# A fourth score bank, split halves, filler products and single stores at the end of a two-layer transformer kernel

## The diff under test

In steps 62 and 63 the scores go through four banks in turn, the fourth being half of `ps_mx`. For turn 63 ScalarE multiplies both halves of `o_sb` by their masks and GpSimd adds them; VectorE keeps the reciprocals and the division. Ten filler products into `ps_st` stand in steps 65 and 66 (3 at head 12 and 2 at head 13 of step 65, 2 at head 1 and 3 at head 9 of step 66). Turns 62 and 63 are stored one by one, in steps 66 and 67.

```diff
--- before.py
+++ after.py
@@ -34,6 +34,7 @@
 SETUP_ACT = [(-4, 11), (-3, 3)]
 SETUP_STEP = -3
 
+BUSY_LAST = {(65, 12): 3, (65, 13): 2, (66, 1): 2, (66, 9): 3}
 BUSY_FIRST, BUSY_NEXT, BUSY_STEPS = 12, 4, (-2, -1)
 UNROLL = 4
 
@@ -61,7 +62,23 @@
 
 ST_BANK = [0, 1, 2] * 5 + [1]
 
+LAST_BANKS = 4
+
 ST_BEFORE = [max(j for j in range(-H, h) if ST_BANK[j % H] == ST_BANK[h]) for h in range(H)]
+
+
+def st_bank(n, h):
+
+    return ST_BANK[h] if n.has(2) else h % LAST_BANKS
+
+
+def st_before(n, h):
+
+    if n.has(2):
+        return ST_BEFORE[h]
+    if n.has(1) and h < LAST_BANKS:
+        return max((j for j in range(-H, 0) if ST_BANK[j % H] == h), default=None)
+    return h - LAST_BANKS
 
 
 class Step:
@@ -201,6 +218,7 @@
         ctxw = sb("ctxw", [128, 2, T])
         ctxn = sb("ctxn", [128, T])
         one_half = sb("one_half", [128, T])
+        last_halves = sb("last_halves", [128, 2, T])
         merged = sb("merged", [128, T])
         shares = sb("shares", [128, T])
         ctxd = sb("ctxd", [128, 2, T])
@@ -253,6 +271,7 @@
         exp_ok = sem("exp_ok")
         pv_ps = sem("pv_ps")
         o_ok, rinv_ok, ctxw_ok, norm_ok = sem("o_ok"), sem("rinv_ok"), sem("ctxw_ok"), sem("norm_ok")
+        last_halves_ok = sem("last_halves_ok")
         last_in, one_half_ok, merged_ok = sem("last_in"), sem("one_half_ok"), sem("merged_ok")
         sums_ps, shares_ok, direct_ok = sem("sums_ps"), sem("shares_ok"), sem("direct_ok")
         y_ps, xb_ok, x1_ok, x1b_ok = sem("y_ps"), sem("xb_ok"), sem("x1_ok"), sem("x1b_ok")
@@ -264,6 +283,11 @@
         SMALL = {"x1T": (-3, x1T_ok, 0), "mrow": (1, mrow_ok, 0), "k": (5, k_ok, 0), "y": (-2, x1_ok, 0),
                  "xnT": (5, xnT_ok, 1), "q": (5, q_ok, 1), "z": (-3, x2_ok, 1), "v": (2, v_ok, 1)}
         ORDER = [[name for name in SMALL if SMALL[name][2] == bank] for bank in range(2)]
+
+        def st_tile(n, h):
+
+            bank = st_bank(n, h)
+            return ps_st[:, bank] if bank < 3 else ps_mx[:, 1]
 
         def small(name):
 
@@ -354,19 +378,25 @@
                 if job == "sums":
 
 
-                    store = n.c % 2 and n.has(-4)
+                    store = n.c % 2 and n.has(-4) and n.c < LAST
+                    store_one = n.c >= LAST - 1
                     waits = []
                     if n.has(-1) and not n.direct(-1):
 
                         waits += [(rsum_in, 64, -1, 0), (o_ok, 1, 0, 0), (rinv_ok, 1, -1, 0)]
                     if store:
                         waits += [(x2_out, 8, -5, 0), (x2_ok, 1, -3, 0)]
+                    if store_one:
+                        waits += [(x2_ok, 1, -3, 0)]
                     reach_all(sp, n, *waits)
                     if n.has(-1) and not n.direct(-1):
                         for r in range(2):
                             for i in range(2):
                                 sp.dma_start(rs[32 * (2 * r + i):32 * (2 * r + i) + 32, :],
                                              o_sb[16 * (1 - r) + i:128:32, n.ring(-1, 2), r]).then_inc(rsum_in, 16)
+                    if store_one:
+                        view = out.rearrange("t (i p) c -> t p i c", p=128)
+                        sp.dma_start(view[(n.c - 4) % HALF], x2[:, 1, n.c % 2]).then_inc(x2_out, 16)
                     if store:
                         sp.dma_start(pair_of(out if n.second(-4) else mid, n, -5), x2[:, (n.c - 5) // 2 % 2]
                                      ).then_inc(x2_out, 16)
@@ -412,7 +442,7 @@
                 if n.c == 0 and n.i is None:
                     sp.dma_start(packed["pack_third"], io["pack_third"]).then_inc(third_in, 16)
             steps(sp, all_jobs)
-            sp.wait_ge(x2_out, 8 * TURNS)
+            sp.wait_ge(x2_out, 8 * TURNS + 16)
 
         @block.gpsimd
         def _(pool):
@@ -509,6 +539,11 @@
             def all_jobs(n):
                 if n.c == 0 and n.i is None:
                     pool.wait_ge(setup_dve, SETUP_DVE)
+                if n.c == TURNS:
+                    pool.wait_ge(last_halves_ok, 2)
+                    pool.wait_ge(direct_ok, TT)
+                    nc.gpsimd.tensor_tensor(merged[:, :], last_halves[:, 0], last_halves[:, 1], ALU.add
+                                            ).then_inc(merged_ok, 1)
                 for job in (POOL_ORDER if n.c + 1 < TURNS else POOL_LAST):
                     step(n, job)
                 if n.c == FIRST + 1:
@@ -558,7 +593,7 @@
                         act.wait_ge(st_ps, n.lin(16, 0, h + 1))
                         if h % 4 == 0:
                             reach(act, pv_ps, n, 4, -1, u + 1)
-                        nc.scalar.activation(pt[:, u, h % 4], ps_st[:, ST_BANK[h]], ACT.Exp,
+                        nc.scalar.activation(pt[:, u, h % 4], st_tile(n, h), ACT.Exp,
                                              scale=float(D) ** -0.5).then_inc(exp_ok, 1)
                     if h == ACT_AT["xnT"] and n.has(5):
                         reach(act, xnT_ps, n, 1, 6)
@@ -575,6 +610,12 @@
                         reach(act, pv_ps, n, 4, 0)
                         reach(act, norm_ok, n, 1, -2)
                         nc.scalar.activation(o_sb[:, n.ring(-1, 2)], ps_pv[:, :, :], ACT.Copy).then_inc(o_ok, 1)
+                        if n.c == TURNS:
+                            act.wait_ge(last_in, 16)
+                            reach(act, o_ok, n, 1, 0)
+                            for r in range(2):
+                                nc.scalar.activation(last_halves[:, r], o_sb[:, n.ring(-1, 2), r], ACT.Copy,
+                                                     scale=half[:, r:r + 1]).then_inc(last_halves_ok, 1)
                     for (w, lot), at in QK_OUT_AT[n.second(5)].items():
                         if h != at or not n.has(5):
                             continue
@@ -761,16 +802,17 @@
                 reach(dve, o_ok, n, 1, 0)
                 if turn:
                     dve.wait_ge(direct_ok, TT * turn)
-                nc.vector.tensor_scalar(one_half[:, :], o_now[:, 0], half[:, 0:1], None, ALU.mult
-                                        ).then_inc(one_half_ok, 1)
-                dve.wait_ge(one_half_ok, turn + 1)
-                nc.vector.scalar_tensor_tensor(merged[:, :], o_now[:, 1], half[:, 1:2], one_half[:, :],
-                                               ALU.mult, ALU.add).then_inc(merged_ok, 1)
+                if turn == 0:
+                    nc.vector.tensor_scalar(one_half[:, :], o_now[:, 0], half[:, 0:1], None, ALU.mult
+                                            ).then_inc(one_half_ok, 1)
+                    dve.wait_ge(one_half_ok, 1)
+                    nc.vector.scalar_tensor_tensor(merged[:, :], o_now[:, 1], half[:, 1:2], one_half[:, :],
+                                                   ALU.mult, ALU.add).then_inc(merged_ok, 1)
                 dve.wait_ge(sums_ps, turn + 1)
-                dve.wait_ge(merged_ok, turn + 1)
                 for i in range(TT):
                     now = slice(i * 128, i * 128 + 128)
-                    nc.vector.reciprocal(shares[:, now], ps_mx[:, n.ring(-1, 2), 0, now]).then_inc(shares_ok, 1)
+                    nc.vector.reciprocal(shares[:, now], ps_mx[:, 0, 0, now]).then_inc(shares_ok, 1)
+                    dve.wait_ge(merged_ok, turn + 1)
                     dve.wait_ge(shares_ok, TT * turn + i + 1)
                     nc.vector.tensor_tensor(ctxd[:, n.ring(-1, 2), now], merged[:, now], shares[:, now], ALU.mult
                                             ).then_inc(direct_ok, 1)
@@ -815,10 +857,14 @@
 
                 if h == 0:
                     reach(pe, mrows_in, n, 16, 1)
-                reach(pe, exp_ok, n, 16, 0, ST_BEFORE[h] + 1)
+                before = st_before(n, h)
+                if before is None:
+                    pe.wait_ge(mx_ok, 16 * TURNS)
+                else:
+                    reach(pe, exp_ok, n, 16, 0, before + 1)
                 r = n.ring(0, 4)
                 for s in range(TT):
-                    last = mm(ps_st[:, ST_BANK[h], s], ks[0:KALL, r, h, s * 128:s * 128 + 128],
+                    last = mm(st_tile(n, h)[:, s], ks[0:KALL, r, h, s * 128:s * 128 + 128],
                               qs[0:KALL, r, h, :], start=True, stop=True)
                 last.then_inc(st_ps, 1)
 
@@ -857,8 +903,10 @@
                 pe.wait_ge(last_in, 16)
                 pe.wait_ge(mx_ok, 16 * TURNS)
                 reach(pe, o_ok, n, 1, 0)
+                if n.c - 1 > DIRECT:
+                    pe.wait_ge(direct_ok, TT * (n.c - 1 - DIRECT))
                 for r in range(2):
-                    last = mm(ps_mx[:, n.ring(-1, 2), 0], swaps[r], o_sb[:, n.ring(-1, 2), r], start=r == 0, stop=r == 1)
+                    last = mm(ps_mx[:, 0, 0], swaps[r], o_sb[:, n.ring(-1, 2), r], start=r == 0, stop=r == 1)
                 last.then_inc(sums_ps, 1)
 
             def small_product(n, name, pieces):
@@ -946,6 +994,8 @@
                         setup(SETUP_PE.index((n.c, h)))
```

(2 more changed lines are left out.)

## What the kernel has to compute

```python
def attn(x):                       # 16 heads of 8; the first layer turns q and k (rope)
    scores = jnp.einsum('bhtd,bhsd->bhts', q, k) / scale
    attn = jax.nn.softmax(scores, axis=-1)
    out = jnp.einsum('bhts,bhsd->bhtd', attn, v)
    return jnp.einsum('btc,oc->bto', out, Wo) + bo

x = x + attn_a(layernorm(x))
x = x + ffn(layernorm(x))          # x @ W.T + b + x @ (up_aux @ lora_up @ lora_down @ down_aux)
x = x + attn_b(layernorm(x))
x = x + ffn(layernorm(x))
```

## Where the time went without the edit

| | before |
|---|---|
| median of three runs | 995.7 us |
| the profiled execution | 995.66 us, span 993.9 us |
| TensorE (PE) busy | 962.6 us, 97% of the span |
| VectorE (DVE) busy | 845.3 us, 85% |
| ScalarE (ACT) busy | 824.6 us, 83% |
| GpSimd (POOL) busy | 677.6 us, 68% |
| mean granted TensorE clock | 0.988 |
| PE share of the chain that ended last | 78% |

### Its profile

One profiled execution on the slowest core, in us unless ns is written; L12 is line 12 of the kernel. 1 busy time (PEld: TensorE's weight loads), 2 busy tenths in 40 slices (PEclk: granted clock), 3 DMA queues, 4 the chain that ended last, 5 costly groups with the idle time before them and its releaser, 6 DMA issues.

```text
span 993.9 us, 31064 instructions
## 1 busy us (share of the span) xinstructions
PE 962.6 (97%) x9716; PEld 647.5 (65%) x9716; DVE 845.3 (85%) x1901; ACT 824.6 (83%) x1795; POOL 677.6 (68%) x949
## 2 busy tenths in 40 slices
PE   5899999999999999999999999999999999999996
PEld 3666666666666666666666666666666666666654
DVE  6888898998899898888888888888888888888865
ACT  4388888888888888888888888888888888888773
POOL 4768888888888888986565655655655665665343
PEclk7999999999999999999999999999999999999998
DMA  5754565565565555556556556556555655655511
GB/s 157 201 168 132 147 172 149 156 164 153 143 169 158 153 153 166 148 147 168 147 156 169 151 140 171 147 147 173 148 150 164 166 146 152 170 155 130 149 48 43
DMA packets 144855, 149.74 MB, mean 151 GB/s; under 512 B 26346, under 2 KB 126954, under 8 KB 135578
## 3 DMA queue, kind: packets, MB, share of 16 engines
q1 hardware_dynamic: 144770, 148.68, 54.7%
HBM read 112.00 MB, written 34.60 MB: 148 GB/s over the span
## 4 chain that ended last, share of the span: by engine, by line
PE 78%; DMA 9%; SPq 6%; DVE 3%; issue 2%; ACT 1%; POOL 0%; POOLq 0%; DVEq 0%; ACTq 0%
PE ps_st L821 22%; PE ps_pv L851 21%; PE ps_mx L838 19%; DMA rs<-o_sb 4%; PE ps_small L922 3%; PE ps_small L888 3%; PE ps_small L914 2%; PE ps_small L908 2%; PE ps_small L891 2%; DVE mx L687 2%; SPq L368 2%; PE ps_small L877 1%; DMA qs<-mrow 1%; PE ps_small L898 1%; DMA ks<-k_dram 1%
## 5 line engine op out<-in xcount | busy, mean ns | idle before, releaser
L687 DVE TENSOR_REDUCE mx<-ps_mx 128x2 f32<-128x512 f32 x1024 | 669.7, 683 | 104.1 <-PE ps_mx L838 96.4
L561 ACT ACTIVATE pt<-ps_st 128x512 f32<-128x512 f32 x1024 | 580.2, 596 | 122.6 <-PE ps_st L821 115.8
L821 PE MATMUL ps_st<-qs,ks 102*128 102x256 bf16 x2048 | 392.2, 273 | 7.3 <-DMA qs<-mrow 3.5
L838 PE MATMUL ps_mx<-ks,qs 100*128 100x256 bf16 x2048 | 393.1, 273 | 5.5 <-DVE mx L687 3.3
L851 PE MATMUL ps_pv<-pt,vpad 128*32 128x256 f32 x4096 | 274.1, 385 | 0.5 <-ACT pt L561 0.5
L821 PEld LDWEIGHTS ps_st<-qs,ks 102*128 102x128 bf16 x2048 | 172.0, 97 | 149.1 <-issue 81.3
L838 PEld LDWEIGHTS ps_mx<-ks,qs 100*128 100x128 bf16 x2048 | 187.5, 98 | 54.7 <-DVE mx L687 21.1
L851 PEld LDWEIGHTS ps_pv<-pt,vpad 128*32 128x32 f32 x4096 | 106.8, 109 | 98.6 <-issue 36.7
L490 POOL TENSOR_TENSOR x1b<-x,pack_rows 128x256 f32<-128x256 f32 x64 | 46.6, 729 | 175.8 <-DVE x L733 145.3
L464 POOL TENSOR_TENSOR ctxw<-o_sb,rb 128x512 f32<-128x512 f32 x62 | 79.3, 1279 | 12.9 <-DMA rb<-scale_dram 12.8
L440 POOL TENSOR_TENSOR part<-rest,part 128x512 bf16<-128x512 f32 x62 | 71.8, 1158 | 4.9
(11 more groups left out here) (96 smaller groups left out, 1005.0 us busy)
## 6 DMA issues: line engine op xcount, KB each, us to landing
qs<-q_dram SPq DMA_DIRECT2D x63, 576.0 KB
ks<-k_dram SPq DMA_DIRECT2D x189, 192.0 KB
rb<-scale_dram SPq DMA_DIRECT2D x124, 128.0 KB
q_dram<-part SPq DMA_DIRECT2D x64, 192.0 KB
k_dram<-part SPq DMA_DIRECT2D x192, 64.0 KB
xa<-in_x SPq DMA_DIRECT2D x16, 256.0 KB, 2.9
xr<-in_x SPq DMA_DIRECT2D x16, 256.0 KB, 3.9
mid<-x SPq DMA_DIRECT2D x16, 256.0 KB, 5.4
```

The source lines that it names most:

```text
L561: nc.scalar.activation(pt[:, u, h % 4], ps_st[:, ST_BANK[h]], ACT.Exp, scale=float(D) ** -0.5).then_inc(exp_ok, 1)
L687: nc.vector.tensor_reduce(mx[:, n.ring(2, 2), :, h], ps_mx[:, h % 2], AX, ALU.max, negate=True).then_inc(mx_ok, 1)
L821: last = mm(ps_st[:, ST_BANK[h], s], ks[0:KALL, r, h, s * 128:s * 128 + 128], qs[0:KALL, r, h, :], start=True, stop=True)
L838: last = mm(ps_mx[:, h % 2, i], qs[0:KMAX, r, h, i * 128:i * 128 + 128], ks[0:KMAX, r, h, :], start=True, stop=True)
```

## Measured

Run time stayed within half a per cent, up by 0.41%.

| | before | with the change |
|---|---|---|
| median of 22 runs | 998.8 us | 1002.28 us |
| ratio, 95% interval | 1 | 1.0041 [1.0023, 1.0059] |
| the profiled execution | 995.66 us, span 993.9 us | 1005.1 us, span 1003.3 us |

What follows compares the result with a forecast made beforehand. Only about 36 us at the end change, so only idle or serial time there can go: 1.5 + 1.0 - 0.1 + 0.4 = 2.8 us, 995.7 - 2.8 = 992.9 us, range 990.5 to 995.8 us.

Steps and rivals of the forecast that it cites:

- The halves: Last turn's division: merging the halves leaves VectorE, so the reciprocal starts sooner in a serial chain; 1.0 us gained.
- The fourth bank: Last two score steps: TensorE runs one head further ahead, cutting ScalarE's 5.1 us wait for scores; 1.5 us gained.
- Fillers: Extra products in the tail: about 0 on the path; the five ahead of the last y product may lose 0.1 us.
- The single store: Kernel's end: half of the final 256 KB store leaves earlier, the rest mostly fixed latency; 0.4 us gained.
- strongest way to the other side: Tail: fillers at fallen clock precede last y and z products, fourth bank brings nothing; about 996.5 us, no separate chance.

## Review

### Why the time rose where a fall was forecast

The main cause is the place of one sum in GpSimd's queue. The change has GpSimd add the halves of the last turn at the head of step 64, ahead of that step's x1b, xb and rstd (two bias sums and the layer norm's reciprocal deviation, for turns 61 and 62). These needed nothing of the last turn: before the change rstd, the last of them, started at 979.69 us, as the last products with the values began (979.68 us), and was done 1.1 us before VectorE's x2 of turn 61 (the result of the linear layer) could use it. Now they stood behind a wait for ScalarE's halves, 6.80 us of idle GpSimd, and that x2 waited on VectorE until rstd was there, 6.70 us; the division of the last turn stands behind that x2 in VectorE's own queue. Moved behind rstd, the same sum made the stretch from the last products with the values to the end 13.46 us instead of 17.50 us and the kernel faster than before, ratio 0.9962 [0.9936, 0.9988], where the change as it is has 1.0041 [1.0023, 1.0059]. The halves part alone, added to the kernel before, lengthened the stretch from 14.22 to 17.41 us (ratio 1.0025 [0.9996, 1.0055]).

The Trainium skill, page "Trainium Architecture — The Big Picture", section "Inside one NeuronCore", says that each engine has its own instruction stream and that the engines meet only in semaphores. The traces agree: GpSimd's 6.80 us at one semaphore held three results that were ready to be made.

Point by point:

- **The halves: the two VectorE instructions that merge them leave VectorE, and the ScalarE halves and the GpSimd sum fit under the swapped sums and the reciprocal, 1.0 us gained.** This step failed. It asked how long the moved work takes (0.91 us on ScalarE, 0.72 us on GpSimd) and not what stands behind it in the queue that it joins, though the prediction itself names GpSimd's rstd as what the final x2 waits for. It cost 3.19 us alone. Even in a harmless place it gives little: with the halves on GpSimd behind rstd the tail was 13.46 us, with the halves on VectorE and all else equal 13.60 us, so 0.14 us and not 1.0. Between these two the reciprocal did start 0.67 us sooner (3.23 against 3.90 us behind the start of the last products with the values), but the sum pushed GpSimd's xb onto VectorE's first division, which then took 0.77 us instead of 0.29 us: 0.48 of the 0.67 us were gone. The collision could be seen before: on VectorE the merging of the last turn took 0.83 us beside a GpSimd sum, and that of the turn before 0.48 us with GpSimd idle.
- **The fourth bank, 1.5 us.** Right in kind. In the traces the two score steps fell from 22.17 to 20.95 us, so 1.2 us; ScalarE still waits where products with the values stand ahead of the next scores.
- **Fillers, about 0, perhaps 0.1 us lost.** Right where the division is early: with ten fillers the tail was 13.46 us and without them 13.45 us (GpSimd's sum behind rstd in both). In the change as it is they cost more. TensorE had idled about 4 us behind the swapped sums, the granted clock was 0.78 in the next 4 us and 0.73 in the 3 us after, and the five fillers of step 65 (ten instructions) took 2.34 us instead of 1.28 us, ahead of the last y products. In the first profile x2 of turn 62 began 0.7 us after its rstd was there (998.00 against 997.30 us), in the second 1.3 us (991.12 against 989.78 us). Counted from the start of the last products with the values, that x2 began at 12.20 us, and at 11.53 us in the kernel with the halves part alone, which has no fillers.
- **The single store, 0.4 us.** Right in kind, a little more in size: 2.25 us from the last x2 to the end in place of 2.82 us, so 0.57 us. The last store landed in 1.8 us instead of 2.3 us.

The sum by the traces: -1.22 for the banks, +3.19 for the halves at the head of the queue, -0.57 for the store, +0.66 for the fillers behind the late division (what is left of 17.50 less 17.41 plus 0.57), together +2.06 us, and +2.7 us in the second trace of the same kernel. Two timings gave 1.0041 [1.0023, 1.0059] and 1.0019 [0.9987, 1.0051]; the sums, as ratios 1.0021 and 1.0027, both lie in the second; the first holds 1.0027 and just leaves out 1.0021. One gap is left. The change and the same kernel with the sum behind rstd differ by 4.04 us, 0.40%, in the traces, but their ratios, taken at different times, are 0.79% apart; the change and the kernel with the halves given back to VectorE, timed together on one chip, are 0.43% apart, and 4.53 us, 0.45%, in the traces. With intervals of 0.2 to 0.3% to each side no run here tells whether the first difference is more than noise. A loss in the unchanged part of the program is not shown: it reached its end (the start of the last score pair of step 61) at 957.5 us before, at 964.9 and 957.3 us in two profiles of the change, and at 957.4 us in the kernel with the sum moved, whose ratio is below 1. What goes with that start is VectorE's waiting for the small gather of sums (rs from o_sb, a transfer through the DMA queues). From 30 us to that start it waited for it 14.8, 16.7 and 17.7 us in all in the three profiles that start at 957.3 to 957.5 us, and 25.9 to 29.7 us in the five that start at 962.1 to 964.9 us. The two profiles of the change fall on either side (17.7 and 26.6 us). Behind the longest such wait, 3.29 us with the change at 945.5 to 948.8 us, TensorE had stood for 2.03 us, and from 950 to 964.8 us the granted clock was 0.89. What sets these waits stays open.

The prediction's strongest way to the other side, fillers at a fallen clock ahead of the last products and a fourth bank that brings nothing, gave 996.5 us. The fillers at a fallen clock ahead of y did happen, behind about 4 us in which the late x2 had left TensorE idle; the bank did bring 1.2 us.

### What to carry to other kernels

When work moves to a less busy engine, price not its length but its wait: write down what stands behind it in that engine's order and who needs those results. If the moved work waits for the newest data, put it behind all work on older data. In a pipeline tail, check also what the moved work pushes onto the critical engine's instructions, since it can lengthen them: here a division on VectorE took 0.77 us beside a GpSimd sum and 0.29 us alone.

### What the runs showed of the hardware

- VectorE and GpSimd slowed each other when both ran instructions with two inputs in the on-chip memory. The same 128x128 division on VectorE took 0.29 us alone and 0.77 us beside GpSimd's 128x256 sum; beside GpSimd's 1.27 us product of 128x512 it took 1.12 us (line 817, at 980.03 us of the profile with the change). GpSimd's own sum took 0.91 us instead of 0.72 us beside VectorE's merging (xb at 983.33 us before). The reciprocal, which reads the sums where TensorE left them, took 0.94 to 0.96 us beside GpSimd's work or not. This is as the Trainium skill has it, page "GPSIMD Engine Reference", section "1. Specifications": the two engines share their interfaces to that memory, with contention for VectorE instructions with two such inputs. The timeline with the change:

```profile
979.74 1.27 POOL L494 TENSOR_TENSOR ctxw<-o_sb,rb 128x512 f32<-128x512 f32 x1 [1.84 <-DMA rb<-scale_dram]
...
980.03 1.12 DVE L817 TENSOR_TENSOR ctxd<-merged,shares 128x128 f32<-128x128 f32 x1
```

- Fillers held a clock that was up, and cost nearly double where it was already down: 1.28 us for the five of step 65 at a granted clock of 1.00 (2.4 GHz), 2.34 us for the same five where the granted clock was 0.50 (1.2 GHz) for most of them (994.8 to 996.8 us of the first profile with the change).
- Halving the last store from 256 to 128 KB took 0.5 us off its way to landing: 2.3 us in each of the three profiles with one last store of 256 KB, 1.8 us in each of the five with 128 KB. The 128 KB store before it took 2.1 to 2.6 us; why it took longer than the last one is not shown.
